# Ternary weight test moved from VectorE to GpSimd, with load buffers of its own and a new order of the opening stage

## The edit

- The comparison |w| > scale/2 leaves VectorE. VectorE writes half the scale in bf16 (`whalf`), GpSimd subtracts it from |w|, compares the difference with zero and multiplies by the sign: three GpSimd passes for each chunk where there was one. TensorE doubles the half scale with a matrix `twice`.
- The last pass, the product with |w| + bf16(scale - |w|), stays on VectorE and writes `wq` directly.
- Each of the six pairs of weight chunks has a buffer of its own, so all are loaded at the start. Two of them lie in the part of `xall` for the last two batches, whose load now waits for eight chunks and is issued behind the rows of tile 1.
- `START` puts the first batch's convolution ahead of its gates, splits the twelve softplus steps in two, forms the home rows of tile 0 right after the convolution, and moves the second batch's normalization, projections and gates (`ahead`) back, the gates between the last weight chunks. The banks of the gates are swapped to suit.
- The scaling of `wo` by `normw` (four ScalarE operations) moves into tile 0.

```diff
--- before.py
+++ after.py
@@ -118,16 +118,16 @@
     return sum(part == kind for (tile, _), parts in places(b).items() if 0 <= tile < i for part, _ in parts)
 
 
-START = [("turn_x", 0), ("dt", 0), ("gate", 0), ("gate", 1), ("weights", 0), ("gate", 2), ("gate", 3),
-         ("weights", 1), ("conv", 0), ("turn_x", 1), ("weights", 2), ("conv", 1), ("ahead", 0), ("weights", 3),
-         ("conv", 2), ("ahead", 1), ("weights", 4), ("conv", 3), ("ahead", 2), ("weights", 5), ("conv", 4), ("ahead", 3),
-         ("dt", 1), ("weights", 6), ("conv", 5), ("weights", 7), ("back_x", 0), ("back_x", 1), ("weights", 8), ("back_x", 2),
-         ("back_x", 3), ("weights", 9), ("back_b", 0), ("weights", 10), ("decays", 0), ("weights", 11),
-         ("decays", 1)]
-WF_IN = "wf_even_in", "wf_odd_in"
+START = [("turn_x", 0), ("conv", 0), ("dt", 0), ("conv", 1), ("weights", 0), ("gate", 0), ("steps", 0), ("conv", 2),
+         ("weights", 1), ("gate", 1), ("steps", 1), ("conv", 3), ("weights", 2), ("gate", 2), ("xn", 1), ("conv", 4),
+         ("weights", 3), ("gate", 3), ("conv", 5), ("weights", 4), ("back_x", 0), ("home", 0), ("weights", 5),
+         ("turn_x", 1), ("weights", 6), ("dt", 1), ("back_x", 1), ("back_x", 2), ("weights", 7), ("back_x", 3),
+         ("back_b", 0), ("decays", 0), ("weights", 8), ("decays", 1), ("weights", 9), ("ahead", 0), ("weights", 10),
+         ("ahead", 1), ("weights", 11), ("ahead", 2), ("weights", 12), ("weights", 13), ("ahead", 3)]
 WEIGHTS_AHEAD = 1
-assert [k for part, k in START if part == "weights"] == list(range(NQ))
+assert [k for part, k in START if part == "weights"] == list(range(NQ + 2))
 DT_STEPS = 12
+START_STEPS = range(6), range(6, DT_STEPS)
 
 
 def rows_of(k):
...
@@ -256,8 +257,16 @@
         hhiT = sb("hhiT", [P, HID], F16)
         hloT = sb("hloT", [P, HID], F16)
 
-        wstage = hh[:].rearrange("p a (b c) -> p (a b) c", c=512)
-        wscale = tf[:].rearrange("p a c -> p (a c)")[:, 0:QR * 256].bitcast(BF16).rearrange("p (b c) -> p b c", c=512)
+        wspare = expo[:, TPB:2 * TPB].rearrange("p i k h -> p (i k h)")
+
+        def wpair(r):
+            return hh[:, r, :] if r < 2 else xall[:, 4 * r:4 * r + 4, :].rearrange("p t d -> p (t d)") if r < 4 else \
+                wspare[:, 1024 * (r - 4):1024 * (r - 3)]
+
+        def wstage(c):
+            return wpair(c // 2)[:, 512 * (c % 2):512 * (c % 2 + 1)]
+
+        whalf = tf[:].rearrange("p a c -> p (a c)")[:, 0:QR * 256].bitcast(BF16).rearrange("p (b c) -> p b c", c=512)
         wabs, wbig, wsign = (
             vt[:, 1].rearrange("p a c -> p (a c)")[:, QR * 256 * n:QR * 256 * (n + 1)].bitcast(BF16)
             .rearrange("p (b c) -> p b c", c=512) for n in range(3))
@@ -266,9 +275,9 @@
         dden = dneg
         fout = sb("fout", [P, 2, DM])
 
-        names = """x0_in x1_in xr_in wi_in wo_in wf_even_in wf_odd_in small_in ident_in const_in
+        names = """x0_in x1_in xr_in wi_in wo_in wf0_in wf1_in wf2_in wf3_in wf4_in wf5_in small_in ident_in const_in
             groups_set mhalf_set aexp aneg_set wo_scaled
-            signs_set q_abs q_sign q_sum q_scale q_big q_gap q_step q_join q_size q_done
+            signs_set q_abs q_sign q_sum q_half q_over q_big q_pick q_gap q_step q_join q_done
             ln_stats ln_step ln_vareps ln_rstd ln_xn
             xnT_ps xnT_sb xhi_sb xlo_sb
             dt_ps dt_raw dt_neg dt_exp dt_step
...
@@ -331,17 +340,16 @@
             sp.dma_start(convb[:], cb_in).then_inc(s["small_in"], 16)
             sp.dma_start(normw[:], nw_in).then_inc(s["small_in"], 16)
             sp.dma_start(dskip[:], bcast(d_in)).then_inc(s["small_in"], 16)
+            def weight_pair(r):
+                sp.dma_start(wpair(r), wf_in[:, 2 * r:2 * r + 2, :].rearrange("p a c -> p (a c)"))\
+                    .then_inc(s[f"wf{r}_in"], 16)
+
             for r in range(2):
-                sp.dma_start(wstage[:, 2 * r:2 * r + 2, :], wf_in[:, 2 * r:2 * r + 2, :])\
-                    .then_inc(s[WF_IN[r % 2]], 16)
+                weight_pair(r)
             sp.dma_start(cst[:, P:N_CONST], const_in[:, P:N_CONST]).then_inc(s["const_in"], 16)
             for r in range(2, NQ // 2):
-                j = 2 * r % QR
-                sp.wait_ge(s["q_sign"], 2 * r + 2 - QR)
-                sp.dma_start(wstage[:, j:j + 2, :], wf_in[:, 2 * r:2 * r + 2, :])\
-                    .then_inc(s[WF_IN[r % 2]], 16)
+                weight_pair(r)
             sp.dma_start(wo[:], wo_in.rearrange("(k p) n -> p k n", p=P)).then_inc(s["wo_in"], 16)
-            sp.dma_start(xall[:, 2 * TPB:TILES, :], xr[:, 2 * TPB:TILES, :]).then_inc(s["xr_in"], 16)
 
             def rows(t0, period, reps, take):
                 if take == 1 and period == 1:
@@ -374,6 +382,9 @@
             for t in range(TILES):
                 if t < TILES - 1:
                     spread_rows(t + 1, (t + 1) % TPB)
+                if t == 0:
+                    sp.wait_ge(s["q_sign"], 8)
+                    sp.dma_start(xall[:, 2 * TPB:TILES, :], xr[:, 2 * TPB:TILES, :]).then_inc(s["xr_in"], 16)
                 if t > 0:
                     store(t - 1)
             store(TILES - 1)
@@ -608,18 +619,20 @@
                     if t > 0:
                         if i == 0 and more:
                             pe.wait_ge(s["dt_raw"], b + 2)
+                        if t == 1:
+                            pe.wait_ge(s["wo_scaled"], DIN // P)
                         mamba_down(t - 1)
                     side(b, i, 4)
 
             def group_sums(c):
                 pe.wait_ge(s["q_abs"], c + 1)
                 if c >= 3:
-                    pe.wait_ge(s["q_size"], c - 2)
+                    pe.wait_ge(s["q_done"], c - 2)
                 mm(QB[c % 3][:], groups[:], wabs[:, c % QR, :], start=True, stop=True).then_inc(s["q_sum"], 1)
 
             def scale_gap(c):
-                pe.wait_ge(s["q_scale"], c + 1)
-                mm(QB[c % 3][:], plus[:], wscale[:, c % QR, :], start=True, stop=False)
+                pe.wait_ge(s["q_half"], c + 1)
+                mm(QB[c % 3][:], twice[:], whalf[:, c % QR, :], start=True, stop=False)
                 mm(QB[c % 3][:], minus[:], wabs[:, c % QR, :], start=False, stop=True).then_inc(s["q_gap"], 1)
 
             def size_sum(c):
@@ -627,55 +640,57 @@
                 mm(QB[c % 3][:], plus[:], wabs[:, c % QR, :], start=True, stop=False)
                 mm(QB[c % 3][:], plus[:], wstep[:, c % QR, :], start=False, stop=True).then_inc(s["q_join"], 1)
 
-            def weights(c):
-                group_sums(c)
-                if c >= 1:
-                    scale_gap(c - 1)
-                if c >= 2:
-                    size_sum(c - 2)
-
             pe.wait_ge(s["ident_in"], 16)
             for part, k in START:
                 if part == "turn_x":
                     if k == 1:
-                        pe.wait_ge(s["xlo_sb"], KT)
+                        pe.wait_ge(s["gate_silu"], TPB)
+                        pe.wait_ge(s["xnat_sb"], 1)
                     front_a(k)
                 elif part == "dt":
-                    if k == 0:
-                        pe.wait_ge(s["wi_in"], 16)
+                    if k == 1:
+                        pe.wait_ge(s["conv_d"], NCH)
                     front_dt(k)
                 elif part == "ahead":
-                    if k >= 2:
+                    if k == 0:
+                        pe.wait_ge(s["dt_raw"], 2)
+                    elif k >= 2:
                         pe.wait_ge(s["gate_silu"], TPB + k - 1)
-                    elif k == 0:
-                        pe.wait_ge(s["xnT_sb"], 2 * KT)
-                        pe.wait_ge(s["xlo_sb"], 2 * KT)
-                    front_gate(1, k, TB[k % 2])
+                    front_gate(1, k, bank[k % 2])
                 elif part == "gate":
                     if k >= 2:
                         pe.wait_ge(s["gate_silu"], k - 1)
-                    front_gate(0, k, bank[k % 2])
+                    elif k == 0:
+                        pe.wait_ge(s["xlo_sb"], KT)
+                    front_gate(0, k, TB[k % 2])
                 elif part == "weights":
                     if k == 0:
                         pe.wait_ge(s["groups_set"], 3)
-                        pe.wait_ge(s["signs_set"], 2)
+                        pe.wait_ge(s["signs_set"], 3)
                         pe.wait_ge(s["dt_raw"], 1)
-                    weights(k)
+                    if k < NQ:
+                        group_sums(k)
+                    if 1 <= k <= NQ:
+                        scale_gap(k - 1)
+                    if k >= 2:
+                        size_sum(k - 2)
                 elif part == "conv":
                     if k == 0:
-                        pe.wait_ge(s["gate_silu"], TPB)
+                        pe.wait_ge(s["wi_in"], 16)
+                        pe.wait_ge(s["xnT_sb"], KT)
                     if k >= 2:
                         pe.wait_ge(s["conv_d"], k - 1)
```

(126 more changed lines are left out.)

## What the kernel has to compute

```python
xn = _layernorm(x)
# branch 1: Mamba-2 layer, D_IN 512, 64 heads of 8, state 128, causal convolution of 4 taps
proj = xn @ in_proj_w.T                      # gate | xBC | dt
xBC = silu(conv_b + sum(conv_w[:, i] * xp[:, i:i + l, :] for i in range(4)))
dt = softplus(dt + dt_bias); A = -exp(A_log)
y = ssd(x * dt[..., None], dt * A, Bm, Cm) + D[..., None] * x
hg = y * silu(gate)
s = (hg * rsqrt(mean(hg * hg) + EPS) * norm_w) @ out_proj_w.T

# branch 2: feed-forward with ternary weights, groups of 64
def ternary_quant(w_fp32, g=64):
    w = w_fp32.astype(bfloat16)
    w_g = w.reshape(-1, g)
    scale = clip(mean(abs(w_g), axis=-1, keepdims=True), 1e-08, None)
    q = clip(round(w_g / scale), -1, 1)
    w_hat = (q * scale).reshape(w.shape)
    return w + stop_gradient(w_hat - w)
gate, up = split(xn @ ternary_quant(w_gate_up).T, 2)
h = silu(gate) * up
g = silu(rms_norm(h) @ ternary_quant(w_proj).T)

return x + s * g
```

## Baseline

| | |
|---|---|
| time, median of 3 runs | 423.25 us (419.97 to 425.08) |
| profiled execution | 422.9 us, span 421.1 us |
| granted clock of TensorE, mean | 0.984 |
| busy: PE, PEld | 367.3 us (87%), 210.8 us (50%) |
| busy: DVE, ACT, POOL | 312.0 us (74%), 223.1 us (53%), 157.0 us (37%) |

### Profiler output for the unedited kernel

The page is one execution under the profiler, slowest core; times in us unless marked ns, Lnnn a source line. Parts: engine busy times, 40 slices in busy tenths (PEclk is TensorE's granted clock), DMA queues, the critical chain, the costliest instruction groups (busy, mean ns, idle before and its releaser), DMA issues.

```text
span 421.1 us, 5022 instructions
## 1 busy us (share of the span) xinstructions
PE 367.3 (87%) x1556; PEld 210.8 (50%) x1556; DVE 312.0 (74%) x544; ACT 223.1 (53%) x415; POOL 157.0 (37%) x157
## 2 busy tenths in 40 slices
PE   0999958674979998999989999999899999898974
PEld 0644535332444566655544665654546665554643
DVE  4889985988586984788896867696968557876641
ACT  1577688332162868463534967373518683343322
POOL 1002233716025262526161623262352454645441
PEclk9999999897899999999999999999999999999989
DMA  7611173141404133323223132424041244344300
GB/s 234 213 51 50 52 230 120 68 136 51 134 24 138 63 100 101 107 95 110 91 73 121 38 123 88 115 87 128 29 139 60 80 130 129 108 130 132 108 0 26
DMA packets 22411, 42.27 MB, mean 100 GB/s; under 512 B 4208, under 2 KB 8944, under 8 KB 22256
## 3 DMA queue, kind: packets, MB, share of 16 engines
q1 hardware_dynamic: 22384, 41.94, 30.7%
HBM read 34.59 MB, written 7.34 MB: 100 GB/s over the span
## 4 chain that ended last, share of the span: by engine, by line
PE 38%; DVE 24%; ACT 11%; DMA 9%; issue 8%; SPq 8%; POOL 1%; POOLq 0%; DVEq 0%; ACTq 0%
PE bank L412 10%; PE bank L481 9%; SPq L365 8%; DMA vt<-scr 5%; DVE ca L1053 3%; PE bank L461 3%; DMA scr<-home 3%; DVE vt L1093 3%; PE bank L508 3%; PE bank L406 3%; DVE bank L1098 2%; PE bank L446 2%; PE bank L399 2%; ACT ca L705 2%; DVE dacc L1040 2%
## 5 line engine op out<-in xcount | busy, mean ns | idle before, releaser
L481 PE MATMUL bank<-vt 128*128 128x512 f32 x160 | 83.7, 622 | 13.4 <-DVE bank L1098 13.0
L1053 DVE SCALAR_TENSOR_TENSOR ca<-bank,convw,ca 128x511 f32<-128x511 f32 (+2 forms) x72 | 53.8, 747 | 21.0 <-ACT ca L705 19.3
L1098 DVE TENSOR_TENSOR bank<-bank,expo 128x512 f32<-128x512 f32 x60 | 41.6, 693 | 22.1 <-PE bank L481 19.9
L921 POOL TENSOR_TENSOR vt<-vt,expo 128x512 f32<-128x512 f32 x48 | 52.5, 1115 | 7.6 <-DMA vt<-scr 7.6
L705 ACT ACTIVATE tf<-bank 128x512 f32<-128x512 f32 x32 | 19.1, 597 | 65.1 <-PE bank L461 65.1
L910 POOL TENSOR_TENSOR hr<-hv,mhalf 128x1 f32<-128x1 f32 x16 | 9.3, 583 | 106.7 <-ACT hv L705 106.7
L481 PEld LDWEIGHTS bank<-vt 128*128 128x128 f32 x160 | 28.2, 195 | 36.3 <-issue 33.7
L412 PE MATMUL bank<-xnT,wi 128*128 128x512 f32 x96 | 45.3, 595 | 0.6 <-DVE ca L1053 0.6
L461 PE MATMUL bank<-wq,xhi 128*128 128x512 bf16 x128 | 39.5, 391 | 6.8 <-issue 3.4
L461 PE MATMUL bank<-wq,xlo 128*128 128x512 bf16 x128 | 39.5, 391 | 0.0
L705 ACT ACTIVATE ca<-bank,convb,convw 128x512 f32<-128x512 f32 x24 | 18.7, 779 | 35.1 <-PE bank L412 34.9
(11 more groups left out here) (108 smaller groups left out, 714.1 us busy)
## 6 DMA issues: line engine op xcount, KB each, us to landing
scr<-home SPq DMA_DIRECT2D x16, 320.0 KB, 2.2
vt<-scr SPq DMA_DIRECT2D x16, 250.0 KB
vt<-scr SPq DMA_DIRECT2D x16, 220.0 KB
vt<-scr SPq DMA_DIRECT2D x32, 100.0 KB
vt<-scr SPq DMA_DIRECT2D x16, 200.0 KB
hh<-in_wf SPq DMA_DIRECT2D x6, 512.0 KB, 3.8
vt<-scr SPq DMA_DIRECT2D x16, 187.5 KB
vt<-scr SPq DMA_DIRECT2D x32, 75.0 KB
```

The lines of the kernel that those rows point to most:

```text
L481: last = mm(SCAN[i % 2][:], vt[:, i % 2, k, DIN:VCOLS], vt[:, i % 2, k, 0:DIN], start=i == 0 and k == 0, stop=k != 3, skip_group_check=True)
L921: tt(v, v, decay((b % 2) * TPB + i, k), ALU.mult).then_inc(s["pre_p"], 1)
L1053: stt(ca[:, c % 2, sh:SEQ], src[:, 0:SEQ - sh], convw[:, c, tap:tap + 1], ca[:, c % 2, sh:SEQ], ALU.mult, ALU.add).then_inc(s[name], 1)
L1098: v.tensor_tensor(acc, acc, decay((b % 2) * TPB + i, E_SCALE + k), ALU.mult).then_inc(s["scaled"], 1)
```

## Forecast, written ahead of the run

Only the opening changes, bounded by VectorE at first, then GpSimd's three passes per chunk: it ends at 72 us, 4.5 earlier, less 2 for tile 0's preparation. Net 2.5 us gained, about 420.5 us; range 413 to 428, within 2% given 0.80.

## On the chip

Slower: a run takes 1.7% more time than it did.

The changed kernel takes 428.25 us (median of 4 runs, 428.03 to 428.72); the kernel before took 423.24 in the runs beside it. The comparison, which draws on all fast runs of the kernel before, gives a ratio of 1.0166 with a 95% interval of 1.013 to 1.0202: slower, by about 7 us of 421.2 (the kernel before in 25 later runs); against the four runs beside it the difference of the medians is 5.0 us. The profiled executions took 428.18 against 422.9 us, span 426.2 against 421.1.

The account below looks back on a forecast made before the run.

Parts of the forecast that it names:

- What ends the opening: Opening stage: VectorE paces the first three chunks, then GpSimd's three passes run nine chunks, ending at 71 us.
- The price of a chunk: GpSimd in the opening: two passes of about 1.15 us, a comparison of 0.6 to 1.1, with hand-offs about 3.2 us.
- When the fourth chunk starts: Opening, GpSimd: after three chunks paced by VectorE's convolution, softplus and second normalization, the fourth can start near 42 us.
- The order and the earlier loads: Opening: no cost given for these; taking 8.3 us of comparison off VectorE, alone, would open the tiles near 68 us.
- The preparation behind the last pass: VectorE's tile 0 preparation follows the last pass: first half product about 6.5 us after the first matmul, not 4.6; 2 lost.
- The strongest way to the other side: Opening: comparison and contention make chunks cost 4.2 us, first matmul at 81, time about 430; slower by over 2% given 0.06.

## Afterwards

### Why the prediction was wrong

The main cause of the outcome: GpSimd's three passes for each weight chunk take 3.9 us, from the fifth chunk at 49.7 us on they run without a pause, and they end at 81.5 us, so that the first feed-forward matmul starts at 82.3 instead of 76.5. With the comparison alone put back on VectorE, all else as changed, the kernel took 421.2 us, the time of the kernel before (ratio 0.9996), against 428.25 with it on GpSimd.

- **What ends the opening: right.** The prediction said that GpSimd would, fed by VectorE for the first three chunks and free-running for nine. The trace shows GpSimd at the end; it waited for VectorE before the fourth chunk (1.8 us) and the fifth (1.1 us) too, and ran freely for eight. With half the work of the late gates on TensorE left out, the changed kernel's opening ended at the same place and the time was 2.3% above the kernel before.
- **The price of a chunk: the step that failed.** The prediction put a chunk at 3.2 us: two passes of 1.15, one of an estimated 0.6 to 1.1, and hand-offs. The one-input pass took 1.53 us on average (1.49 undisturbed), longer than the two-input passes of 1.16, so a chunk takes 3.92 us. Over nine chunks that is 6.5 us, the largest part of the 10.3 us by which the first feed-forward matmul missed its forecast of 72 us. The estimate had taken a pass that reads one operand to be no dearer than one that reads two; no row said so. Replacing the comparison with a maximum left the pass at 1.49 us. With this pass left out the kernel took 416.5 us.
- **When the fourth chunk starts: mis-sized by 2.6 us.** The prediction said 42 us, the trace says 44.6. Some of VectorE's small f32 passes stretched beside GpSimd's: the first step of the softplus polynomial took 1.26 us against 0.29 before, the product with A 1.26 against 0.43, three polynomial steps 2.46 where 1.3 was due, the second normalization 2.5 us against 1.4. The prediction named this stretching and put no number on it. TensorE's clock also stood at half from 40.4 to 43.8 us; VectorE then waited 1.5 us for the last piece of the convolution, and GpSimd 1.1 us before the fifth chunk, a pause that the prediction did not have. The Trainium skill's page "SBUF — State Buffer", section "Who interferes with whom", says that a VectorE pass with two SBUF inputs contends with a GpSimd pass that reads SBUF. The trace agrees for the product with A, 1.26 against 0.43 us beside a two-input GpSimd pass, but not beside the one-input comparison, where three such VectorE passes took 0.42 or 0.43 us.
- **The order and the earlier loads: their cost was missed.** The prediction counted the comparison's removal from VectorE as worth an opening at 68 us if nothing else stood in the way. With the comparison on VectorE in the new order the first feed-forward matmul came at 82.0, and with the GpSimd comparison left out altogether at 77.2. In both it waits for the last of the four gates of the second batch between the last chunks: TensorE is half idle between 30 and 40 us (4.9 of 10 busy with the comparison on VectorE, 9.2 before) and has to catch up later. The first of these traces had the clock at half for two stretches of the opening, the second for none, and how much of the 4.8 us between them that makes is not shown. In the old order GpSimd also gets its chunks sooner: with the move alone made in the kernel before, the eighth chunk started at 56.5 us instead of 61.8, and the kernel took 423.5 us, 2.3 us over the kernel before. The move costs 2.3 us (0.5 to 4.0), the rest nothing that is clear of noise, both together 7.
- **The preparation behind the last pass: right in kind, too large.** It was put at 2 us (first half product 6.5 us behind the first matmul instead of 4.6). It was 0.9 us (5.4 behind it). Another 1.5 us came instead from the clock: TensorE idled 2.9 of 4.2 us before the second half of tile 0's gate matmuls, the granted clock fell to 0.50, and they took 3.45 us instead of 1.91.
- **The strongest way to the other side came true, or nearly.** It was a chunk of 4.2 us, first matmul at 81 and a time of 430 us. The nine chunks took 4.1 us each, pause included, the matmul came at 82.3, and the time was 428.25, just outside the range that ended at 428. The ratio of 1.0166 still lies within 2%, to which 0.80 had been given; what failed there is the direction, 2.5 us gained in the forecast and 5 to 7 lost.

Still open: how much of the 11.7 us that the kernel without GpSimd's comparison gained on the changed one is the pass and how much the clock, and why the kernel with half the late gates and the comparison on VectorE gained nothing in time (420.5 against 421.2, both even with the kernel before) though its first half product came 2.1 us earlier.

### What to carry to other kernels

Work taken off a busy engine and given to an idle one in more passes has to be priced as a chain: passes times chunks, from the moment at which the engine can be fed without a pause, against the end of the stage today. A pass without a row of its own must be bounded upwards by more than its nearest neighbour, above all on GpSimd. A new order of a stage and a move between engines can each be nearly free and cost 7 us together, when the order feeds late the engine to which the move gives the long chain.

### What the runs showed of the hardware that was not expected

- GpSimd's one-input pass (tensor_scalar, 128x512, bf16 to bf16) took 1.49 us undisturbed, its two-input passes of the same shape 1.15; the maximum costs what the comparison costs. The Trainium skill's "GPSIMD Engine Reference", section "Engine selection", calls one-input work "roughly line-rate" and two-input work about twice slower than VectorE. The second is borne out in kind, 1.15 us against 0.69 for VectorE's two-input comparison of this shape; but that a one-input pass is the cheaper one on GpSimd is not so here, and the measurement decides.
- Which GpSimd pass a short VectorE pass meets made the difference: beside the one-input comparison two-input f32 passes kept their length, and behind the start of a two-input GpSimd pass a VectorE pass waited, one with a single input too. The changed kernel's trace shows both within 3 us:

```profile
25.13 1.49 POOL L988 TENSOR_SCALAR vt<-vt 128x512 bf16<-128x512 bf16 x1
...
25.83 0.43 DVE L1058 TENSOR_TENSOR dz<-dexp,dneg 128x256 f32<-128x256 f32 x1
26.29 0.42 DVE L1060 TENSOR_TENSOR dw<-dz 128x256 f32<-128x256 f32 x1
26.70 1.15 POOL L991 TENSOR_TENSOR vt<-vt 128x512 bf16<-128x512 bf16 x1
26.75 1.26 DVE L1062 TENSOR_SCALAR dacc<-dw 128x256 f32<-128x256 f32 x1
```

The last of these, the first step of the polynomial, has one input (f32 in SBUF to f32 in SBUF), took 0.29 us in the kernel before, and ends 0.16 us after the GpSimd pass. The runs with the maximum and with the halved gates show the same lengths to 0.01 us. It does not hold for every pass: one of the normalization's took 0.77 us beside the comparison against 0.41 before.
